# Bias of the first batch added from its tile, loads ahead of a store's wait, and two gate units that wait for their own banks

## The edit

Three things change. The bias tile of batch 0 is no longer stored to DRAM: GpSimd's DMA adds it from the tile, and its first two additions are issued together ahead of the low parts of block 1; `make_bias(0)` moves behind the next block's normalization and the first eviction, and VectorE takes the next statistics ahead of one centering. The load of the rows two blocks on is issued before the wait for the residual. The first two gate units wait each for the eviction that frees their own banks, where they waited for all.

```diff
-            def store_bias(b):
-                sp.wait_ge(bias_rows_ready, b + 1)
-                sp.dma_start(bias_dram[b], bias_rows[b]).then_inc(bias_out, 16)
+            def store_bias():
+                sp.wait_ge(bias_rows_ready, 2)
+                sp.dma_start(bias_dram, bias_rows[1]).then_inc(bias_out, 16)
             for q in range(NB):
-                if 0 < q < NB - 1:
-                    load_x(x_toks[0, q + 1], q + 1)
                 if q + 1 < NB:
                     reach(sp, x2_out, 16 * q)
                     load_rows((q + 1) % 2, rows_of_block(0, q + 1))
                 last = q == NB - 1
                 if last:
-                    store_bias(1)
+                    store_bias()
                     load_early_rows()
                 if q == 0:
                     load_idx(AHEAD, 0)
-                    store_bias(0)
                 for w in range(AHEAD * (q + 1) + (q == 0), AHEAD * (q + 2) - last):
                     load_idx(w, w % 2)
+                if q + 2 < NB:
+                    load_x(x_toks[0, q + 2], q + 2)
...
                 r = R_A[n] % 2
                 pool.wait_ge(rows_in[r], 16 * (R_A[n] // 2 + 1))
-                pool.wait_ge(bias_out, 16 * (b + 1))
-                nc.gpsimd.dma_start(R[r][:], bias_dram[b], accum_op=ALU.add).then_inc(rows_added[r], 16)
+                if b == 0:
+                    pool.wait_ge(bias_rows_ready, 1)
+                else:
+                    pool.wait_ge(bias_out, 16)
+                nc.gpsimd.dma_start(R[r][:], bias_rows[0] if b == 0 else bias_dram, accum_op=ALU.add) \
+                  .then_inc(rows_added[r], 16)
-            for q in range(NB - 1):
+            add_bias_rows(0, 0)
+            for q in range(1, NB):
                 add_bias_rows(q, 0)
-                split_lo(q + 1, hq[0], hq[1])
-            add_bias_rows(NB - 1, 0)
+                split_lo(q, hq[0], hq[1])
...
                 tanh(q, 1); square(q, 0); tanh(q, 2)
                 if q == 0:
                     half_idx(w + 3, 1)
-                square(q, 1)
-                if q == 0:
                     tanh(q, 3)
+                    norm(q + 1)
+                    square(q, 1)
+                    summed_out(w, 0)
                     act.wait_ge(row_ready, 1)
                     make_bias(0)
-                if not last:
-                    norm(q + 1)
-                if q:
+                else:
+                    square(q, 1)
+                    if not last:
+                        norm(q + 1)
                     tanh(q, 3)
-                summed_out(w, 0)
+                    summed_out(w, 0)
                 square(q, 2); square(q, 3)
...
-            act.wait_ge(bias_out, 16 * BATCH)
+            act.wait_ge(bias_out, 16)
+            for r in range(2):
+                act.wait_ge(rows_added[r], 16 * NB // 2)
...
                     masks(w + 1, 1)
+                    rope_relu(q, q, 3)
+                    stats(q + 1)
                     center(q, 1)
-                    rope_relu(q, q, 3)
...
-                if not last:
+                if q and not last:
                     stats(q + 1)
...
-            pe.wait_ge(w_built, SUMMED)
             for g in range(G):
                 if g == 0:
                     for s in range(S):
                         pe.wait_ge(lo_ready, K * (LN_B[s] + 1))
+                        pe.wait_ge(w_built, SUMMED - S + 1 + s)
                         gate_up(g, 0, s)
```

More of the change, by code:

```diff
@@ L97, in build @@
     x2_dram = nc.dram_tensor("x2_dram", (BATCH, NB, P, A * C), F32, kind="Internal").ap()
-    bias_dram = nc.dram_tensor("bias_dram", (BATCH, P, K * C), F32, kind="Internal").ap()
+    bias_dram = nc.dram_tensor("bias_dram", (P, K * C), F32, kind="Internal").ap()
     x_toks = x.rearrange("b (m a p) n -> b m p a n", p=P, a=A)
```

## The program it belongs to

```python
mod = (silu(c) @ wmod).reshape(B, 6, 1, -1)            # sa, ca, ga, sb, cb, gb; ga, gb kept away from 0
h = layernorm(x) * (1 + ca) + sa
Q = relu(rope_rotate(h @ W_Q))
H = tanh(Q + hh_b)
g = group_norm_rows(H) * gn_weight + gn_bias           # 32 groups of 16 channels
g = swapaxes(g, -2, -1).reshape(B, T, C)
x = x + ga * g
h = layernorm(x) * (1 + cb) + sb
gate, up = h @ lut[gate_idx].T, h @ lut[up_idx].T
x = x + gb * ((silu(gate) * up) @ lut[down_idx].T)
```

## Where the time went without the edit

| | before |
|---|---|
| time, median of 3 runs | 1009.84 us (1009.22 to 1011.77) |
| the profiled execution's own time | 1010.04 us |
| its span | 1008.2 us |
| TensorE busy | 924.3 us (92%) |
| VectorE busy | 597.6 us (59%) |
| ScalarE busy | 432.1 us (43%) |
| 41 to 81 us (block 0): TensorE, VectorE, ScalarE busy | 25.58, 36.46, 26.83 us of 40 |
| 81 to 124 us (block 1): the same | 31.21, 38.62, 27.91 us of 43 |
| 124 to 168 us (block 2): the same | 32.03, 38.43, 26.70 us of 44 |
| 250 to 368 us (first gate units): the same | 117.92, 110.66, 90.15 us of 118 |
| 424 to 1008 us: the same | 569.95, 260.60, 173.04 us of 584 |
| TensorE idle before the transposes of L1166, all of the run | 42.6 us, of it 26.3 behind ScalarE's affine step L503 |

### Profiler output for the unedited kernel

How to read it: one execution, slowest core, us unless ns; L and a number is a source line. 1 busy time by engine, 2 the same in 40 slices (tenths; PEclk the granted TensorE clock), 3 DMA queues, 4 the chain that set the end, 5 groups by cost and what they waited for, 6 DMA issues and landing times.

```text
span 1008.2 us, 12879 instructions
## 1 busy us (share of the span) xinstructions
PE 924.3 (92%) x4364; PEld 431.8 (43%) x4364; DVE 597.6 (59%) x1379; ACT 432.1 (43%) x652; POOL 137.1 (14%) x127
## 2 busy tenths in 40 slices
PE   4948668868999999999999999999999999999998
PEld 1324334333444444444444444444444444444443
DVE  5988989994899983338988863322223332222312
ACT  2475757468877742256255233312223331222200
POOL 3011202033333321122022001100000110000000
PEclk9969788989999999999999999999999999999999
DMA  8658365720000032240533314230000212000001
GB/s 283 189 125 230 99 193 167 236 78 32 22 21 26 15 136 84 92 136 13 167 72 98 81 47 194 74 104 0 0 0 1 73 42 95 0 0 0 11 32 42
DMA packets 33738, 83.44 MB, mean 83 GB/s; under 512 B 2848, under 2 KB 2976, under 8 KB 30624
## 3 DMA queue, kind: packets, MB, share of 16 engines
q1 hardware_dynamic: 32544, 74.54, 22.4%
q0 software_dynamic: 1152, 8.39, 4.5%
HBM read 64.04 MB, written 18.87 MB: 82 GB/s over the span
## 4 chain that ended last, share of the span: by engine, by line
PE 68%; DVE 16%; ACT 6%; issue 5%; DMA 5%; SPq 0%; POOL 0%; DVEq 0%; ACTq 0%
PE ps L1211 33%; PE ps L1247 22%; PE ps L1200 4%; DMA xa<-x_dram 4%; PE ps L1178 3%; DVE hid L846 3%; DVE st L765 2%; PE ps L1166 2%; PE ps L1223 2%; DVE R L832 1%; ACT xa L493 1%; ACT w_all L555 1%; ACT h L503 1%; PE ps L1258 1%; DMA w_all<-wmod_dram 1%
## 5 line engine op out<-in xcount | busy, mean ns | idle before, releaser
L1211 PE MATMUL ps<-h,w_all 128*128 128x512 f16 x1920 | 416.5, 379 | 3.3 <-ACT w_all L555 2.5
L1211 PEld LDWEIGHTS ps<-h,w_all 128*128 (+1 forms) x1920 | 187.7, 98 | 229.5 <-ACT w_all L555 3.0
L1247 PE MATMUL ps<-w_all,hid 128*128 128x512 f16 x1056 | 229.7, 379 | 0.4 <-DVE w_all L1093 0.4
L1247 PEld LDWEIGHTS ps<-w_all,hid 128*128 128x128 f16 x1056 | 103.3, 98 | 123.9 <-issue 0.9
L889 DVE SCALAR_TENSOR_TENSOR hd<-ps,col,sg 128x512 f32<-128x512 f32 x80 | 59.9, 749 | 128.7 <-ACT sg L525 128.3
L525 ACT ACTIVATE sg<-ps,col 128x512 f32<-128x512 f32 x80 | 54.8, 685 | 170.6 <-PE ps L1211 170.3
L914 DVE SCALAR_TENSOR_TENSOR hd<-ps,col,gbB 128x512 f32<-128x512 f32 x32 | 24.0, 751 | 140.5 <-PE ps L1247 140.1
L493 ACT ACTIVATE xa<-xa,ln_sb 128x512 f32<-128x512 f32 x60 | 44.0, 805 | 125.9 <-DVE ln_sb L775 125.9
L1200 PE MATMUL ps<-hid,w_all 128*128 128x512 f16 x352 | 89.1, 415 | 8.1 <-DVE hid L846 8.0
L540 ACT ACTIVATE hid<-hd 128x512 f16<-128x512 f32 (+1 forms) x88 | 55.0, 628 | 85.7 <-DVE hd L889 69.7
L1178 PE MATMUL ps<-WQ,work 128*128 128x512 f16 x384 | 85.4, 379 | 6.3 <-DVE work L794 3.2
(11 more groups left out here) (116 smaller groups left out, 766.1 us busy)
## 6 DMA issues: line engine op xcount, KB each, us to landing
R<-x_dram SPq DMA_DIRECT2D x16, 1024.0 KB, 6.9
xa<-x_dram SPq DMA_DIRECT2D x14, 1024.0 KB, 5.6
hid<-idx_dram SPq DMA_DIRECT2D x44, 256.0 KB, 5.5
R<-bias_dram POOLq DMA_DIRECT2D x8, 1024.0 KB, 9.0
out_dram<-R SPq DMA_DIRECT2D x32, 256.0 KB, 2.2
x_dram<-R SPq DMA_DIRECT2D x7, 1024.0 KB, 5.1
w_all<-wmod_dram SPq DMA_DIRECT2D x6, 1024.0 KB, 13.2
h<-idx_dram SPq DMA_DIRECT2D x11, 256.0 KB, 2.6
```

What stands on the lines that cost most here:

```text
L1211: ins = nc.tensor.matmul(bank(GU[2 * s + t]), W[wp][:, bass.ds(at, P)], h2[hp][:, s, k], start=(k == 0 and i == 0), stop=(k == K - 1 and i ...
L1247: ins = nc.tensor.matmul(bank(QY[par]), hid[hp][:, bass.ds(at, P)], W[wp][:, w_at:w_at + BLK], start=(j == 0 and i == 0), stop=(j == J - 1 ...
```

## A guess before measuring

VectorE was taken to bound the first batch's attention, 41 to 250 us. Loads -3.5, block 0 +1.8 and gate units -0.6 summed to -2.3 us, giving 1007.5 us, range 1005.3 to 1009.4.

## Measured

Run time stayed within half a per cent, down by 0.35%.

| | before | after |
|---|---|---|
| time, median of 7 runs each | 1009.84 us (1008.62 to 1011.77) | 1006.35 us (1005.90 to 1007.60) |
| ratio, with its 95% interval | | 0.9965 (0.9954 to 0.9976) |
| span of the profiled execution | 1008.2 us | 1004.5 us |
| VectorE's wait for the next rows, 41 to 250 us | 3.5 us | none |
| TensorE busy | 924.3 us | 921.6 us |

The change makes the kernel 3.5 us, or 0.35%, faster, with 0.24 to 0.46% as the interval. The prediction had 1007.5 us in a range of 1005.3 to 1009.4.

The account below looks back on a forecast made before the run.

Parts of the forecast that it names:

- The likeliest band: Whole kernel: time within 0.3% of the kernel before, chance 0.58; faster by over 0.3% had 0.36, slower 0.06.
- The term of the loads: First batch's attention: next rows' loads, issued before the store that waits for the residual, remove both VectorE waits, -3.5 us.
- Dropping the bias store: Block 0: the bias store was already off the path that counts, so dropping it gives nothing.
- The term of block 0: Block 0: square 0.63 and bias copies 2.55 delay the affine step, less 1.3 us: +1.9, taken as +1.8.
- The credit for the earlier statistics: Block 0: statistics ahead of one centering let the normalization start 1.3 us earlier, taken off the added ScalarE work.
- The term of the gate units: First gate units: of TensorE's 2.50 us wait only -0.6 us is booked, as VectorE then paces the table building.
- The opposite way that was named: Block 0: two added-bias transfers issued together land after the residual needs them, 4 us more, giving 1011 us.

## Review

### Why the prediction was right, and where its terms were off

The main cause of the gain is that VectorE, the bound of the first batch's attention, no longer waits for the next rows. The waits were 1.21 and 2.28 us in the kernel before and are gone after. With the loads issued behind the residual's store again and the bias additions issued late again, everything else as changed, 2.7 us of waits returned and the time was 1009.66 us, against 1009.54 us of the kernel before beside it; with the early loads back in, and the additions still late, it was 1005.44 us.

**The direction and the range held.** Forecast were 1007.5 us, 1005.3 to 1009.4; measured were 1006.35 us. The likeliest band, within 0.3%, was given 0.58; the measured 0.35% is just beyond it, with an interval of 0.24 to 0.46% on both sides of the border. The sum was 1.2 us short, and it came that near because its errors cancelled in part: loads, gate units and a clock term that it lacked gave 0.17, 0.56 and 1.2 us more than booked, block 0 cost 0.35 us more, and 0.35 us was lost again after the gate units. Two statements of it do not come out of its own numbers: VectorE was busy 0.91, 0.90 and 0.87 of the first three blocks, not over nine tenths of each, and 4 us above 1007.5 us is 1011.5 us, not 1011.

**The term of the loads, -3.5 us, was right in size and told half of the means.** The two waits gave 1.30 and 2.37 us between the same instructions of the two traces. But the prediction put them down to the loads' place in the queue alone. The change does two things, each of which is enough to take the waits away: it issues the loads 2.2 and 5.9 us earlier (79.45 and 118.91 us against 81.66 and 124.83), the first of them although the block was 2 us late, and it lets GpSimd issue the bias additions, 1 MB each, ahead of its own arithmetic, so that they no longer run beside the loads. With the loads put back and the additions early, they landed in 7.7 and 8.3 us, against 10.7 and 11.9 before, and nothing waited; the time was 1007.03 us, beside 1005.87 us of the changed kernel, and its profile had lost 1.3 us in one projection at a lower clock. With the additions put back and the loads early, they took 11.6 and 10.7 us, and nothing waited either, at 1005.44 us. That two queues feed the same engines is what the Trainium skill states (DMA: Bandwidth & Descriptors, in the section "Issuing engines are not separate DMA queues": DMAs of the sync and gpsimd engines run on the same 16 DMA engines and interleave); the trace agrees, with 11.6 us for a load beside an addition and 8.3 us for the same load without one.

**Dropping the bias store gave no gain that was found, as forecast, but no run had it alone.** With the loads and the additions put back and the bias still added from the tile, the ratio was 0.9999 (0.9988 to 1.0009). That kernel also kept the new order of block 0, which costs 2.15 us in the traces, and the gate's waits, which give 1.16, so by these two figures it does not exclude a gain of about 1 us. Its two waits for rows were 0.38 and 0.44 us shorter than in the kernel before, as its loads landed in 10.4 and 11.6 us and not in 10.7 and 11.9.

**The term of block 0, +1.8 us, was near the measured +2.15, in part by luck.** The prediction added the square and the bias copies, 0.63 + 2.55 us, to ScalarE's full stretch, and took off 1.3 us for the earlier statistics. The trace after has this form: the normalization began 1.40 us earlier (54.39 against 55.79 us), the stretch from it to the affine step grew by 2.85 us, and the affine step came 1.45 us later, where 1.9 had been worked out. The rest of the 2.15 is TensorE's clock, which was not in the sum: the sums behind that step took 9.18 us against 8.55, at a granted clock of 0.77 against 0.83. In a second execution of the changed kernel they took 8.83 us, and block 0 cost 1.79 us. The credit for the earlier statistics holds only together with the moved copies: with the copies alone moved back into ScalarE's gap the normalization began 1.5 us earlier than in the kernel before (54.25 against 55.79 us) and the affine step did not (66.06 against 65.95), since ScalarE's conversion ahead of it waited for masks of VectorE that ended at 62.4 us, and at 62.3 in the kernel before. So the new order is a loss, and the copies are its cost. With the copies moved back alone the kernel took 1004.88 us and with both orders put back 1004.40 us, against 1006.35 and 1005.87 of the changed kernel; the intervals of their ratios overlap (0.9936 to 0.9964 and 0.9933 to 0.9960, against 0.9954 to 0.9976), but the residual of block 0 shows it, at 77.72 and 78.02 us against 80.38 and 79.93.

**The term of the gate units, -0.6 us, was too small; it measured -1.16.** The prediction read the end of the stage, where TensorE waits for the last built weights, as VectorE's pace. In the trace after, the third unit starts 3.86 us earlier and the weights are done 4.05 us earlier, where the last eviction ahead of the stage had come 2.89 us earlier; from the third unit to the last weights it is 107.59 us before and 107.40 after, and TensorE is busy in all of the 64 us from 300 to 364 us. So VectorE's building, busy 62.9 of these 64 us before and 62.8 after, follows TensorE, through ScalarE's silu, and does not hold it. Alone, this part made the kernel 1.0 to 2.8 us faster (ratio 0.9981, 0.9972 to 0.9990), and TensorE's wait for the first product, which the prediction had worked out from 258.96 us, is there with 1.52 us.

**A term was missing: TensorE's clock.** In each of the two blocks with a wait the stretch from the statistics to the residual behind them was 29.05 us in the trace before and 28.45 us after, 1.2 us in all. It goes with the granted clock: 0.66 and 0.64 from 102 to 122 and from 146 to 166 us before, 0.74 and 0.75 after. In block 2 TensorE was idle 4.09 us after the wait for rows and ran the next eight transposes in 1.97 us; without the wait it was idle 1.73 us and took 1.09 us. But this is no sure gain of the change: with loads and additions put back these stretches were 28.45 and 28.46 us in spite of the waits, and with the gate's waits alone changed it was 28.50 us behind a wait of 1.87 us. The 29.05 us stand in the one profile of the kernel before and in no other, so the 1.2 us may belong to that execution.

**The opposite way that was named,** the two additions issued together landing after the residual needs them, did not come: the residual waited 0.3 us in all, for TensorE. With the old orders and both transfers issued together the residual of block 0 began at 78.02 us, against 78.31 in the kernel before.

The part that is left open is the time of the loads tried alone: 1007.37 us (1.2 to 3.8 us faster), less than their share of the whole change in the traces. Its profile shows 1.7 us lost in a projection and 1.5 us at the first gate units, both at a low clock; whether each of its runs had these was not seen.

### What to carry to other kernels

A wait at a load has two cures, an earlier issue and less traffic beside it; look up what other transfer is in flight in that stretch, on every queue, before the gain is put down to one line of the diff. Work that sat in an engine's gap was free here, and moved behind the next step it cost; whether an earlier start gives anything back is found by following the chain to the next wait on another engine, not by adding durations alone. Where a stage ends in a wait for another engine, see whether that engine was itself waiting for the first one at each step before it is taken as the pace.

### What the runs showed of the hardware

That a faster stretch of TensorE can be followed by a slower one was not expected. The same matmuls of block 0, with the same instructions ahead of them, took 8.83 us in a profile of the changed kernel and 7.57 us in one with the order of the loads put back; in the second TensorE then stood idle 2.08 us for VectorE instead of 1.14, and the projection behind took 11.82 us instead of 10.52, with a granted clock of 0.92 from 81 to 102 us instead of 1.00. Three of the ten profiles showed this (12.21, 12.12 and 11.82 us, behind sums of 7.57 to 7.67 us); in the other seven the projection took 10.5 us, behind sums of 8.18 to 9.22 us. So one profile against another can be off by 1.3 to 1.7 us by this alone. The Trainium skill (TensorE: Matmul & The Clock Gate, in the part on the HAM clock gate) says of the matmuls at the start of a kernel that how many of them run at the low clock varies from run to run of the same kernel. Here, in the midst of the kernel, two profiles of the changed kernel agree with that: the same sums took 9.18 and 8.83 us, at a granted clock of 0.77 and 0.80.
